# Two-layer transformer block on one core: units' split ahead of the last statistics, pauses after transfers, more banks for two units, three chunks summed by TensorE

### What does this kernel compute?

```python
# two layers on x of (16, 256, 128); h = layernorm(x) * (1 + c) + s, with a gate g of |g| >= 0.25 per batch
x = x + ga * L0_attn(h)        # causal softmax attention, 16 heads
x = x + gb * L0_ffn(h)         # attention, then 8 experts, all of them for every token
x = x + ga * L1_attn(h)        # linear attention
x = x + gb * L1_ffn(h)         # top 2 of 8 experts, by gathering and scattering:
#   xb = zeros(E * capacity + 1, C).at[slot].set(xf[src])
#   y  = gelu(xb @ w1[e]) @ w2[e]
#   out = zeros(T, C).at[src].add(weight * y) + bias
```

### Which lines change?

The last chunk's statistics are ordered behind the split of unit 1. The hold on `send` by TensorE's progress is gone; in its place GpSimd runs four memsets on dead tiles, and waits for them, after every four transfers of the units 0 to 13 and of the last chunk's routing. Unit 14's answers use two banks and unit 15's four, so that `ans` can read a column as its `down2` ends. The chunks 2, 4 and 6 are summed on TensorE (identity matmuls of 512 columns into PSUM: x, answer, answer), with one VectorE operation for the gate; their x is divided by the gate beforehand. Nine more matmuls (`keep`) run on TensorE between the last `down2` and these sums. The spread of layer 1's gates is ordered later, and some durations of the plan are altered (DMA 1.5 for 3.5).

```diff
-LAG, CLOSED = 11, 60
-def behind(i): ...
+RESTED = UNITS - 2
+BANKS = [1] * (UNITS - 2) + [2, 4]
+BY_PE, KEPT = (2, 4, 6), 9
...
-            p.step("rt_d", b, work="pool:5 dma:3.5", after=[...])
+            p.step("rt_d", b, work=f"pool:{5 if n < NCH - 1 else 6.5} dma:1.5", after=[...])
...
+        pieces_first = [("ft", 1)] if n == NCH - 1 else []
...
-        statistics(1, 0, n, [("ag", b) for b in range(BPC * n, BPC * n + BPC)], (20 + n, 0, 1), MOE - 300)
+        statistics(1, 0, n, [("ag", b) for b in range(BPC * n, BPC * n + BPC)] + pieces_first, (20 + n, 0, 1), MOE - 300)
...
-        p.step("fetch", u, work="sp:.5 dma:3.3", ...)
+        p.step("fetch", u, work="sp:.5 dma:2.5", ...)
...
-        bank = p.buffer("bank")
+        banks, columns = [p.buffer("bank") for _ in range(BANKS[u])], CT // BANKS[u]
...
-        p.step("send", u, work="pool:5.1 dma:3.5", after=[("ans", u), (("down2", *behind(CT * u + CT - 1)), "pe")])
-    spread(1, [*[("ag", b) for b in range(B)], *[("la_q", b) for b in range(B - BPC, B)]])
+        p.step("send", u, work=f"pool:{6.6 if u < RESTED else 5.1} dma:1.5", after=[("ans", u)])
+    spread(1, [*[("ag", b) for b in range(B)], ("rt_c", NCH - 1)])
...
+    bank = p.buffer("bank")
+    p.step("keep", work=f"pe:{.9 * KEPT}", after=[(("down2", UNITS - 1, CT - 1), "pe")], opens=[(0, bank)], closes=[(0, bank)], bank=bank)
     for n in range(NCH):
         p.step("yin", n, ...)
-        p.step("sum", n, work="dve:2.15", urgent=0 if n else -20, after=[("yin", n)])
+        if n in BY_PE:
+            bank = p.buffer("bank")
+            p.step("sum_p", n, work="pe:2.75 dve:.75", after=[("yin", n), ("keep",)], opens=[(0, bank)], closes=[(1, bank)], bank=bank)
+        else:
+            p.step("sum", n, work="dve:2.15", urgent=0 if n else -20, after=[("yin", n)])
...
+            def keep():                                  # TensorE
+                for _ in range(KEPT):
+                    last = eng.matmul(bank(held("bank", "keep")), ident[:, :], hid[:, 0, 0, :], start=True, stop=True)
...
+            def sum_p(n):                                # TensorE
+                for k, rows in enumerate((x[:, ts, :], yb[n][:, 0, :, :], yb[n][:, 1, :, :])):
+                    last = eng.matmul(bank(i), ident[:, :], rows.rearrange("p t c -> p (t c)"), start=k == 0, stop=k == TOPK)
...
             def ans(u):                                  # VectorE
-                w.wait_ge(*done("down2", u, CT - 1))
...
                 for m in range(CT):
+                    w.wait_ge(*done("down2", u, m | last))
...
+                if b // BPC in BY_PE:                    # bias, VectorE: x / gate + bias
+                    eng.reciprocal(T(k)[:, 0:C], gb_tok[:, b, :])
+                    eng.tensor_tensor(xs, xs, T(k)[:, 0:C]..., ALU.mult)
+                    eng.tensor_tensor(xs, xs, row("L1_ffn_bias")..., ALU.add)
...
+            def sum_p(n):                                # VectorE
+                eng.tensor_tensor(x[:, ts, :]..., bank(held("bank", "sum_p", n))..., gb_tok[...]..., ALU.mult)
...
+                if b // BPC == NCH - 1:                  # rt_d, GpSimd
+                    pause()
+            def pause():
+                for mask in (mask_qk, mask_kq, rows_qk, rows_kq):
+                    last = eng.memset(mask[:, :, :], 0.0)
+                last.then_inc(chain.sem, chain.more())
+                w.wait_ge(chain.sem, chain.n)
...
             def send(u):
-                    w.wait_ge(*done("down2", *behind(CT * u + m)))
...
+                if u < RESTED:
+                    pause()
```

More of the change, by code:

```diff
@@ L98, in apart, with last_sum @@
     return [(("up", n + 2, 0, FC - 1), "pe")] if b % BPC and n + 2 < NCH else []
+def last_sum(n):
+    return ("sum_p" if n in BY_PE else "sum", n)
 def normed(l, second, b):
@@ L152 @@
     "bias": ("bias", "dve"),
-    "yin": ("final", ""), "sum": ("final", "dve"), "store": ("final", ""), "wmod1": ("setup", ""), "free": ("fill", ""),
+    "yin": ("final", ""), "sum": ("final", "dve"), "keep": ("final", "pe"), "sum_p": ("final", "pe dve"), "store": ("final", ""), "wmod1": ("setup", ""), "free": ("fill", ""),
 }
@@ L648, in route @@
             one("rt_b", b, "pe:.22 act:.8", [("ln_t", 1, 1, b), ("tab",), ("rt_e", g)] + ([("rt_d", b - 2)] if b >= 2 else []), rank, chain)
-            p.step("rt_d", b, work="pool:5 dma:3.5", after=[("rt_b", b), ("rt_v", g), ("rt_w", g), *fills, *apart(b)], rank=rank, chain=chain)
+            p.step("rt_d", b, work=f"pool:{5 if n < NCH - 1 else 6.5} dma:1.5", after=[("rt_b", b), ("rt_v", g), ("rt_w", g), *fills, *apart(b)], rank=rank, chain=chain)
     p.hurried = 20 + NCH - 2
     for n in range(NCH):
+        pieces_first = [("ft", 1)] if n == NCH - 1 else []
         for b in range(BPC * n, BPC * n + BPC):
@@ L663, in order_steps @@
         here = B - BPC if u < EARLY else B
-        p.step("fetch", u, work="sp:.5 dma:3.3", after=[("rt_d", b) for b in range(here)] + ([("ans", u - RINGS)] if u >= RINGS else []))
+        p.step("fetch", u, work="sp:.5 dma:2.5", after=[("rt_d", b) for b in range(here)] + ([("ans", u - RINGS)] if u >= RINGS else []))
         split, bank, hid = p.buffer("parts"), p.buffer("bank"), p.buffer("hid")
@@ L672, in order_steps @@
                    closes=[(1, bank)] + ([(0, split)] if f == FC - 1 else []), bank=bank, hid=hid, parts=split)
-        bank = p.buffer("bank")
+        banks, columns = [p.buffer("bank") for _ in range(BANKS[u])], CT // BANKS[u]
         for k in range(CT):
+            bank = banks[k // columns]
             p.step("down2", u, k, work="pe:.85", after=[("up2", u, f) for f in range(FC)] + [("w2", e // 2)]
-                   + ([("down2", u, k - 1)] if k else []), rank=at + 110 + k, opens=[(0, bank)] if k == 0 else [],
+                   + ([("down2", u, k - 1)] if k else []), rank=at + 110 + k, opens=[(0, bank)] if k % columns == 0 else [],
                    closes=[(0, hid)] if k == CT - 1 else [], bank=bank, hid=hid)
         p.step("ans", u, work="dve:1.3", after=[("down2", u, CT - 1), *[("rt_b", b) for b in range(RINGS * CHUNK // S)]]
-               + ([("send", u - RINGS)] if u >= RINGS else []), closes=[(0, bank)], bank=bank)
-        p.step("send", u, work="pool:5.1 dma:3.5", after=[("ans", u), (("down2", *behind(CT * u + CT - 1)), "pe")])
-    spread(1, [*[("ag", b) for b in range(B)], *[("la_q", b) for b in range(B - BPC, B)]])
+               + ([("send", u - RINGS)] if u >= RINGS else []), closes=[(0, bank) for bank in banks])
+        p.step("send", u, work=f"pool:{6.6 if u < RESTED else 5.1} dma:1.5", after=[("ans", u)])
+    spread(1, [*[("ag", b) for b in range(B)], ("rt_c", NCH - 1)])
     for b in range(B):
@@ L685, in order_steps @@
                opens=[(0, tile)], closes=[(0, tile)], tmp=tile)
+    bank = p.buffer("bank")
+    p.step("keep", work=f"pe:{.9 * KEPT}", after=[(("down2", UNITS - 1, CT - 1), "pe")], opens=[(0, bank)], closes=[(0, bank)], bank=bank)
     for n in range(NCH):
         p.step("yin", n, work="sp:.6 dma:3.5", after=[("send", u) for u in range(UNITS if n else EARLY)] + [("bias", b) for b in range(B)])
-        p.step("sum", n, work="dve:2.15", urgent=0 if n else -20, after=[("yin", n)])
-        p.step("store", n, work="sp:.42 dma:2.5", after=[("sum", n)])
+        if n in BY_PE:
[3 more added lines that the diff above has]
+            p.step("sum", n, work="dve:2.15", urgent=0 if n else -20, after=[("yin", n)])
+        p.step("store", n, work="sp:.42 dma:2.5", after=[last_sum(n)])
     p.run()
@@ L1131, in store @@
                 ts = slice(CT * n, CT * (n + 1))
-                w.wait_ge(*done("sum", n))
+                w.wait_ge(*done(*last_sum(n)))
                 eng.dma_start(out_v[:, ts, :], x[:, ts, :]).then_inc(result_out, 16)
@@ L1483, in down2 @@
                          k).then_inc(sem("down2", "pe"))
+            def keep():
+                for c in cleared("bank", "keep"):
+                    w.wait_ge(*c)
+                for _ in range(KEPT):
+                    last = eng.matmul(bank(held("bank", "keep")), ident[:, :], hid[:, 0, 0, :], start=True, stop=True)
+                last.then_inc(sem("keep"), 1)
+            def sum_p(n):
+                i, ts = held("bank", "sum_p", n), slice(CT * n, CT * (n + 1))
+                w.wait_ge(y_in[n], 16)
+                for b in range(BPC * n, BPC * (n + 1)):
+                    w.wait_ge(*done("bias", b))
+                for c in cleared("bank", "sum_p", n):
+                    w.wait_ge(*c)
+                for k, rows in enumerate((x[:, ts, :], yb[n][:, 0, :, :], yb[n][:, 1, :, :])):
+                    last = eng.matmul(bank(i), ident[:, :], rows.rearrange("p t c -> p (t c)"), start=k == 0, stop=k == TOPK)
+                last.then_inc(sem("sum_p", "pe"))
             def sg_m(l, n):
@@ L1622, in _ @@
                     "la_v": la_v, "la_o": la_o, "la_a": la_a, "la_1": la_1, "la_2": la_2, "la_x": la_x, "rt_s": rt_s,
```

(29 more changed lines are left out.)

### What did one profiled run look like?

The page is one execution under the profiler, slowest core; times in us unless marked ns, Lnnn a source line. Parts: engine busy times, 40 slices in busy tenths (PEclk is TensorE's granted clock), DMA queues, the critical chain, the costliest instruction groups (busy, mean ns, idle before and its releaser), DMA issues.

```text
span 1013.8 us, 20377 instructions
## 1 busy us (share of the span) xinstructions
PE 923.1 (91%) x7878; PEld 752.2 (74%) x7878; DVE 626.0 (62%) x1989; ACT 570.0 (56%) x965; POOL 276.3 (27%) x380
## 2 busy tenths in 40 slices
PE   5599889988979999999999999999999997999980
PEld 3354546545658988989989899898989986889970
DVE  8978778578449766355654546555455765863325
ACT  4468876775785565355464455554455462754420
POOL 4436540320110321021113222022321103146760
PEclk9699999989999999999999999999999998999995
DMA  5765342553871000000000000000000103023416
GB/s 135 205 138 152 96 128 68 139 143 141 202 167 65 2 1 2 1 1 12 11 1 23 1 14 9 4 20 1 22 1 12 32 22 104 20 56 86 121 41 224
DMA packets 81757, 66.42 MB, mean 66 GB/s; under 512 B 8667, under 2 KB 72185, under 8 KB 81661
## 3 DMA queue, kind: packets, MB, share of 16 engines
q1 hardware_dynamic: 76452, 56.44, 20.8%
q0 software_dynamic: 4320, 8.27, 2.5%
q10 hardware_dynamic: 888, 0.42, 0.1%
HBM read 33.78 MB, written 31.59 MB: 64 GB/s over the span
## 4 chain that ended last, share of the span: by engine, by line
PE 76%; ACT 8%; DVE 8%; SPq 4%; issue 3%; DMA 1%; POOL 0%; POOLq 0%; DVEq 0%; ACTq 0%
PE psum L1466 27%; PE psum L1443 20%; PE psum L1286 4%; PE psum L1224 3%; DVE maxes L1814 2%; PE psum L1518 2%; PE psum L1240 2%; SPq L1080 1%; PE psum L1267 1%; PE psum L1366 1%; PE psum L1194 1%; PE psum L1216 1%; ACT ew L2316 1%; PE psum L1388 1%; PE psum L1345 1%
## 5 line engine op out<-in xcount | busy, mean ns | idle before, releaser
L1466 PEld LDWEIGHTS psum<-ew,big 128*128 128x128 f32 x2560 | 316.7, 192 | 18.8 <-ACT big L2421 2.9
L1466 PE MATMUL psum<-ew,big 128*128 128x128 f32 x2560 | 324.1, 276 | 1.3 <-ACT big L2421 1.3
L2421 ACT ACTIVATE big<-psum,cols 128x512 f32<-128x512 f32 x256 | 174.6, 688 | 178.6 <-PE psum L1443 177.2
L1443 PE MATMUL psum<-parts,q_stack 128*128 128x512 f32 x640 | 220.0, 425 | 1.5 <-ACT big L2336 1.0
L2709 POOL DMA_INDIRECT routed<-big,slot_i x64 | 63.4, 990 | 247.1 <-DVE slot_i L2158 168.8
L1814 DVE TENSOR_REDUCE maxes<-psum 128x4 f32<-128x1024 f32 (+1 forms) x96 | 114.1, 1217 | 21.4 <-PE psum L1240 21.0
L1443 PE MATMUL psum<-parts,k_stack 128*128 128x512 f32 x320 | 126.0, 394 | 0.0
L1969 DVE SCALAR_TENSOR_TENSOR hT<-psum,gates,hT 128x128 f32<-128x128 f32 x256 | 72.0, 344 | 86.4 <-PE psum L1466 86.2
L1443 PEld LDWEIGHTS psum<-parts,q_stack 128*128 128x128 f32 x640 | 105.1, 191 | 11.6 <-ACT big L2336 1.2
L2725 POOL DMA_INDIRECT answers<-hT,to x64 | 62.5, 976 | 61.6 <-DVE hT L2177 38.3
L1443 PEld LDWEIGHTS psum<-parts,k_stack 128*128 128x128 f32 x320 | 60.1, 188 | 13.6
(11 more groups left out here) (403 smaller groups left out, 1539.1 us busy)
## 6 DMA issues: line engine op xcount, KB each, us to landing
q_stack<-q_pieces SPq DMA_DIRECT2D x32, 192.0 KB, 3.5
k_stack<-k_pieces SPq DMA_DIRECT2D x32, 192.0 KB, 4.5
routed<-empty_row SPq DMA_DIRECT2D x4, 1040.0 KB, 12.5
big<-routed SPq DMA_DIRECT2D x16, 260.0 KB, 2.9
answers<-gb_tok SPq DMA_DIRECT2D x4, 1024.0 KB, 11.3
q_pieces<-gb_tok SPq DMA_DIRECT2D x16, 192.0 KB, 2.1
k_pieces<-gb_tok SPq DMA_DIRECT2D x15, 192.0 KB, 2.1
x<-in_L_attn_x SPq DMA_DIRECT2D x4, 512.0 KB, 5.9
```

The source lines that it names most:

```text
L1443: last = eng.matmul(bank(i), w1_part(wp, e)[:, fs], parts[2 * xk + xp][:, :], start=n == 0, stop=n == 2)
L1466: last = eng.matmul(psum[:, i, k * C:(k + 1) * C], hid[:, r, f, k * P:(k + 1) * P], ew2[:, e, f, :], start=f == 0, stop=f == FC - 1)
L2421: eng.activation(hid[:, held("hid", "up", n, e, f), f, :], bank(held("bank", "up", n, e, f)), ACT.Relu, bias=col("L0_ffn_b1", e * FC + f)) ...
```

### What were the times without the change?

| what | before |
|---|---|
| median of the runs | 1016.09 us |
| profiled execution: its time, its span | 1015.54 us, 1013.8 us |
| TensorE, VectorE, ScalarE, GpSimd busy | 91%, 62%, 56%, 27% |
| share of TensorE in the chain that ended last | 76% |
| TensorE busy in 840 to 860 us, in 940 to 980 us | 13.53 of 20, 40.00 of 40 |
| granted clock of TensorE, 850 to 854, 856 to 860, 862 to 864 us | 1.00, 0.50, 1.00 |
| granted clock, 980 to 984, 984 to 988, from 988 us on | 1.00, 0.92, 0.50 |
| DMA share and GB/s, 996 to 1000, 1000 to 1004, 1004 to 1008 us | 1.02 and 418, 1.01 and 348, 0.83 and 249 |
| `out<-x`, from issue to landing, min/median/max | 2.3/2.6/6.8 us |

### What was expected?

TensorE was taken to bound the kernel up to its last down2 at 983.7 us, then GpSimd's transfers, then VectorE's sums. Gains of 1 + 3.3 = 4.3 us gave 1011.8 us, range 1004 to 1018.

### Did it help?

New time over old: 1.0058, so slower.

The changed kernel took 1019.99 us (median of ten runs, 1017.34 to 1022.82); the kernel before took 1013.90 us beside it. The ratio is 1.0058 with a 95% interval of 1.0042 to 1.0074: 4.3 to 7.5 us slower. The forecast was 1011.8 us and faster, counted from the 1016.09 us of the first three runs of the kernel before.

The account below looks back on a forecast made before the run.

Parts of the forecast that it names:

- the first two parts: The split near 850 us and GpSimd's transfers with their pauses: together 1 us gained.
- the third: The seven sums at the end: 14.9 us back to back become 10.7 us; 3.3 us of the 4.2 us kept.
- The pauses' price: On GpSimd: a pause about 1.5 us, a unit 6.6 us against TensorE's 6.8 us, 117 us in all without idle time.
- GpSimd's last transfer: At the end of GpSimd's work: done at 990 us, where it ended at 991.2 us before.
- The first answer: Start of GpSimd's load of answers: near 872 us instead of 882.7 us.
- "a little" idle time: On GpSimd from the first answer on: 117 us of work without idle time, 990 us with a little of it.
- The way to the other side: Three units sent before the last routing, GpSimd unbroken from about 919 to 1002 us: about 1020 us; slower had 0.17.
- The sums on TensorE: Last stretch: four sums of 2.15 us and three of 0.7 us, TensorE's first some 5 us; 3.3 us gained.
- The early split: Near 850 us: split ends near 855 to 857 us, TensorE's gap filled about 3 us sooner, last chunk slips up to 4 us.

### Why was the prediction wrong?

The main cause of the slowdown is the sixteen pauses of GpSimd (four memsets and a wait behind every four transfers). With them alone left out of the changed kernel the ratio to the kernel before fell from 1.0058 to 1.0010 (0.9985 to 1.0036), about 4.9 us (2 to 8 us by the two intervals); with them alone added to the kernel before it took 1.7% more (1.1 to 2.3%), 1033.14 us. The remaining 0.1% is inside its interval. The prediction was 1011.8 us, 4.3 us faster; the measured ratio of 1.0058 is 5.9 us slower.

Times below are counted from F, the first read of rows that the last stage routed, because executions with the same steps reached F up to 8.2 us apart. The traces before and after then differ by 5.7 us: the last `down2` of TensorE comes 2.6 us later (136.1 against 133.5 us behind F), from there to the first read of the last answers it is 5.5 us more (14.3 against 8.8 us), and from that read to the end 2.4 us less (18.9 against 21.3 us). The prediction left the last `down2` where it was, gave 1 us of gain for the first two parts together, and had only the third with the right sign.

**The pauses' price: right.** The prediction put a unit with a pause at 6.6 us of GpSimd and the whole load from the first answer on at 117 us. The trace shows 6.65 us for a unit.

**GpSimd's last transfer: the step that failed.** The prediction said that the spare banks and the earlier split would be "mostly eaten by the pauses: 1 us gained", with the last transfer at 990 us. It started at 993.62 us, and that in an execution that reached the first read of routed rows (F) 4.7 us earlier. Counted from F its start went from 139.95 to 148.03 us, 8.1 us later. The forecast sum gave 990 us for the end of GpSimd's work, 139.8 us behind the F of the kernel before; the end came 149.0 us behind F, 9.2 us later than forecast. Two parts:

- The first answer was forecast near 872 us, about 22 us behind F and 10.7 us sooner than before, without a row for it. It came at 872.36 us, but F had come at 845.59 us, so it was 26.8 us behind it, 5.6 us sooner than before. The agreement of the absolute times was luck.
- GpSimd was taken as working with "a little" idle time. From the first answer to the end of the last transfer it was 122.2 us, 5 us above its load of 117 us. Most of that are three waits: 2.6 us for the third unit's answer at 888 us, 1.4 us ahead of the last routing and 1.1 us at 972 us, each beyond the usual idle time.

The prediction compared a unit's 6.6 us on GpSimd with TensorE's 6.8 us (13.5 us for two units in the traces) and found room. But behind the last routing twelve units were left at 916.55 us, and at 6.65 us against 6.8 us a late start is hardly ever made up, where four transfers of 1.28 us without a pause make up 1.7 us a unit. Once a load equals the stretch that is left, each microsecond of late start or idle time goes into the end. GpSimd had 16.7 us of slack in the kernel before (108.5 us from the first answer to the last transfer's end, less 72 transfers of 1.28 us); the pauses asked for 25 us.

**The way to the other side** was named and priced: fewer units sent before the last routing, then GpSimd without a break, 1020 us. Its mechanism is the one that came: GpSimd had almost no break from 916.55 us on. Its figures did not come: four units were sent and not three, and the work ended at 994.6 us, 149.0 us behind F, where 1002 us would be 151.8 us behind the F before. Its own steps do not give 1020 us either: 1002 us is 10.8 us behind the 991.2 us of the kernel before, which with the 3.3 us of the sums gives 1023.6 us. That the median was 1019.99 us is luck. The mechanism deserved the larger chance.

**The sums on TensorE: the gain at the end smaller than forecast, and its bill left out.** Forecast was 3.3 us, with the first sum at half clock and some 5 us long. It was 5.0 us long, and the stretch from the reads of the answers to the end shrank by 2.4 us. The forecast had added up VectorE's part, 10.7 us; the end came with TensorE's three sums, 1000.89 to 1011.3 us, and one gate operation behind them. With the sums given back to VectorE that stretch was 2.6 us longer with the pauses and 1.6 us longer without them. But the sum had no term for the bias steps, which need six reciprocals of 0.94 us, each with a wider multiplication behind it (0.42 us against 0.28 us). This is VectorE between 905 and 930 us in the changed kernel, grouped by line (count, busy time, mean ns):

```profile
L2220 DVE RECIPROCAL tmp<-gb_tok 128x128 f32<-128x128 f32 x5 | 4.7, 944 | 0.0
...
L2220 DVE RECIPROCAL big<-gb_tok 128x128 f32<-128x128 f32 x1 | 0.9, 944 | 0.0
```

They stand on VectorE in front of an answer, and TensorE waits with its next transposes for that answer to empty its bank:

```profile
925.45 1.06 PE L1646 MATMUL psum<-ident,big 128*128 128x128 f32 x8 [2.91 <-DVE hT L2209]
```

Without the pauses the sums on VectorE took 1012.50 us and those on TensorE 1015.95 us, ratios to before of 0.9992 and 1.0010, and by their traces F to the last `down2` is 4.5 us shorter without the reciprocals (some of it the clock, which fell twice between 900 and 940 us in the one trace and not in the other). With the pauses it is 3.5 us shorter without them (132.6 against 136.1 us), at a granted clock of 1.00 from 860 to 940 us in both traces; there GpSimd, which sets the end, takes most of it back, and the ratios, 1.0058 with TensorE's sums and 1.0075 without, lean the other way by 1.7 us. Both of these differences between ratios are smaller than their intervals (some 3 us either way). So no net effect of this part can be told from zero.

**The early split: it filled its gap, and nothing came of it.** The prediction said that TensorE would start 3 us sooner and the last chunk slip by up to 4 us. TensorE's first `up2` came 5.0 us behind F and not 11.9 us, so 6.8 us sooner; the last routing came 57.4 us behind F and not 52.6 us, 4.8 us later. With the order of statistics behind the split taken away and no pauses the kernel took 1014.01 us against 1013.66 us, ratio 1.0004 (0.9982 to 1.0026), and with it 1.0010 (0.9985 to 1.0036). That run does not undo all of it: TensorE's first `up2` still came 6.6 us behind F. What the whole earlier start is worth was not measured. The last `down2` is reached no sooner. In the changed kernel TensorE is idle for 2.7 us in 880 to 900 us and 3.2 us in 920 to 940 us, against 1.3 us and none before.

**The hold's removal** was given no price. It was not tried by itself. Without pauses and without the hold the last transfers stand as far behind TensorE as before (9.2 against 8.8 us to the first read of answers), so it shows no effect at the end. The spare banks of the units 14 and 15 and the nine extra matmuls were not tried by themselves either.

What stays open: the kernels without pauses differ from each other by less than 0.2%, and the intervals are wider than that; which of them is worth a microsecond is read from single traces only.

### What carries over to other kernels?

When a change gives an engine more work, compare its whole load with the stretch from its first ready input to the point that sets the end, and count every wait of that stretch as lost; near equality the engine can set the end, as here, and the chain of waits of the kernel before, which shows 76% TensorE, will not say so. An operation moved off the last stretch has to be paid where it is prepared: look who waits behind it there. Before two spans are compared, find a mark shared by both traces ahead of the change: the eight executions here, with the same steps up to that mark, reached it up to 8.2 us apart.

### What did the runs show of the hardware that had not been expected?

GpSimd's memsets hold up small casts of VectorE. The cast of the answers' row numbers, 128x4, in the source view of its line (duration in ns, min/median/max), before, in the changed kernel, and without the pauses:

```profile
L2171 DVE CAST to<-big x16: 156/160/332, 881.2 to 981.2; 128x4 int32<-128x4 f32 x16
```

```profile
L2202 DVE CAST to<-big x16: 157/165/1851, 871.2 to 980.6; 128x4 int32<-128x4 f32 x16
```

```profile
L2202 DVE CAST to<-big x16: 152/160/210, 873.7 to 985.7; 128x4 int32<-128x4 f32 x16
```

The sixteen casts were busy for 9.6 us with the pauses and 2.6 us without; with the pauses added to the kernel before, for 9.2 us and not 3.0 us. In the timeline of the changed kernel one of them lasts until the memsets that began at 941.38 us are over, and the next operation of VectorE starts at that moment:

```profile
941.05 1.44 DVE L2202 CAST to<-big 128x4 int32<-128x4 f32 x1
...
942.49 0.61 DVE L2209 TENSOR_SCALAR hT<-psum,big 128x128 f32<-128x128 f32 x2
```

The Trainium skill, page "SBUF — State Buffer", section "Who interferes with whom", says that VectorE and GpSimd share one pair of SBUF ports, that a cast can enter a mode of VectorE that takes this pair too, and that the engine that issues first has the pair for its whole instruction while the other is blocked. By that rule a cast from SBUF to SBUF can be held up by a memset, and the trace agrees that it is held up (1.44 us for 0.16). By the records, which are rough for GpSimd, this cast had begun 0.33 us ahead of the first memset and lasted over all four, so a lock for one instruction alone is not shown. These waits are a second cost of the pauses, on VectorE; how much of the 4.9 us is theirs was not separated.

The nine extra matmuls of TensorE did not keep its clock up until the sums. They ended at 989.6 us, the first sum began at 1000.89 us, and the granted clock was 1.00 in 988 to 992 us, 0.52 in 992 to 996 us, and stayed near 0.50 until about 5 us behind the start of that sum.
